# The combine product of a soft mixture of experts in plain fp32, with its operands held once

**Profile.** One profiled execution on the slowest core, in us unless ns is written; L12 is line 12 of the kernel. 1 busy time (PEld: TensorE's weight loads), 2 busy tenths in 40 slices (PEclk: granted clock), 3 DMA queues, 4 the chain that ended last, 5 costly groups with the idle time before them and its releaser, 6 DMA issues.

```text
span 1418.3 us, 24292 instructions
## 1 busy us (share of the span) xinstructions
PE 1319.1 (93%) x8077; PEld 1130.7 (80%) x8077; DVE 955.8 (67%) x1871; ACT 821.7 (58%) x1643; POOL 393.2 (28%) x315
## 2 busy tenths in 40 slices
PE   5878989999998889999999898999999798999998
PEld 4767658898897658888898666888889665888888
DVE  6667767677757776778767675877784776443433
ACT  3145876665535776556544677566553588555552
POOL 0002124444301114445400213354510212444420
PEclk9889999999999999999999999999999999999999
DMA  4000014343200003434300003433400001333310
GB/s 156 23 1 1 1 50 137 125 129 111 72 31 1 1 30 126 128 114 130 96 8 24 0 1 109 133 118 115 128 22 31 1 0 53 108 92 100 98 40 31
DMA packets 90384, 94.80 MB, mean 67 GB/s; under 512 B 6804, under 2 KB 82120, under 8 KB 90312
## 3 DMA queue, kind: packets, MB, share of 16 engines
q1 hardware_dynamic: 90312, 93.90, 21.6%
HBM read 86.03 MB, written 4.21 MB: 64 GB/s over the span
## 4 chain that ended last, share of the span: by engine, by line
PE 83%; DVE 9%; ACT 4%; issue 2%; SPq 1%; DMA 1%; DVEq 0%; ACTq 0%
PE ps L488 24%; PE ps L490 23%; PE ps L489 23%; PE ps L493 7%; PE ps L703 6%; PE ps L507 2%; DVE dT L1536 1%; ACT dT L1022 1%; ACT d L860 0%; DVE sm L1429 0%; DVE mx L1431 0%; DVE v_lo L1205 0%; DVE xT_lo L1205 0%; DVE slot_lo L1546 0%; DVE yT_lo L1205 0%
## 5 line engine op out<-in xcount | busy, mean ns | idle before, releaser
L488 PE MATMUL ps<-w_hi,hT_lo 128*128 128x256 f32 x1024 | 293.0, 286 | 0.7
L490 PE MATMUL ps<-w_hi,hT_hi 128*128 128x256 f32 x1024 | 289.5, 283 | 0.0
L489 PE MATMUL ps<-w_lo,hT_hi 128*128 128x256 f32 x1024 | 289.1, 282 | 0.0
L1050 ACT ACTIVATE ps<-ps,b1T 128x512 f32<-128x512 f32 x256 | 167.9, 656 | 130.1 <-PE ps L490 129.9
L439 POOL TENSOR_TENSOR w_lo<-w_in,w_hi 128x512 fp32r<-128x512 f32 x128 | 165.0, 1290 | 252.7 <-ACT w_hi L860 252.6
L444 POOL TENSOR_TENSOR w_lo<-w_in,w_hi 128x512 fp32r<-128x512 f32 x128 | 165.9, 1296 | 241.6 <-DVE w_hi L1560 241.6
L1205 DVE TENSOR_TENSOR hT_lo<-ps,hT_hi 128x512 fp32r<-128x512 f32 x256 | 173.9, 687 | 78.4 <-ACT hT_hi L860 69.6
L488 PEld LDWEIGHTS ps<-w_hi,hT_lo 128*128 128x128 f32 x1024 | 195.2, 191 | 22.1 <-DVE eo_f L1567 11.1
L488 PE MATMUL ps<-slot_hi,w_lo 128*128 (+1 forms) x512 | 204.5, 399 | 2.6 <-DVE slot_lo L1546 2.6
L489 PEld LDWEIGHTS ps<-w_lo,hT_hi 128*128 128x128 f32 x1024 | 195.3, 191 | 9.7
L490 PE MATMUL ps<-slot_hi,w_hi 128*128 (+1 forms) x512 | 201.9, 394 | 0.0
(11 more groups left out here) (272 smaller groups left out, 2619.0 us busy)
## 6 DMA issues: line engine op xcount, KB each, us to landing
w_in<-in_L_ffn_w_dram SPq DMA_DIRECT2D x256, 256.0 KB, 2.8
xrow<-in_x_dram SPq DMA_DIRECT2D x14, 768.0 KB, 4.8
b_b<-in_L_ffn_b_dram SPq DMA_DIRECT2D x32, 128.0 KB, 3.0
out_dram<-hres SPq DMA_DIRECT2D x16, 256.0 KB, 2.0
gray<-gray SPq DMA_DIRECT2D x28, 112.0 KB, 2.3
x_p<-in_x_dram SPq DMA_DIRECT2D x2, 768.0 KB, 4.8
sn_n<-n_L_ffn_slot_embeds_dram SPq DMA_DIRECT2D x1, 1024.0 KB, 9.2
gray<-gray SPq DMA_DIRECT2D x28, 15.0 KB, 2.1
```

What stands on the lines that cost most here:

```text
L488: nc.tensor.matmul(o, w_lo, x_hi, start=first, stop=False, skip_group_check=shared)
L489: nc.tensor.matmul(o, w_hi, x_lo, start=False, stop=False, skip_group_check=shared)
L490: return nc.tensor.matmul(o, w_hi, x_hi, start=False, stop=last, skip_group_check=shared)
L1050: nc.scalar.activation(bank(k), bank(k), ACT.Gelu, bias=b1T[:, bass.ds(e * J + j, 1)])\
```

**Starting point.**

| | us |
|---|---|
| time, median of 3 runs (1416.65 to 1418.51) | 1418.27 |
| the profiled execution: its own time | 1420.2 |
| its span | 1418.3 |
| TensorE matmul busy | 1319.1 (93%) |
| VectorE busy | 955.8 (67%) |
| ScalarE busy | 821.7 (58%) |
| the three groups of combine matmuls, busy (256 matmuls each) | 73.8, 72.4, 72.2 |
| TensorE idle at the transposes of `cexp`, ended by `cT_lo` (4 times) | 6.7 |
| idle of the weight loader ahead of the experts' loads for `w_hi,hT_lo`, ended by `eo_f` | 11.1 |

**Computes.**

```python
combine = softmax(logits.reshape(b, n, e * s), axis=-1)      # 257 tokens x 1024 slots
...
h = gelu(einsum('besd,edh->besh', slots, w1) + b1)
eo = einsum('besh,ehd->besd', h, w2) + b2                    # 8 experts x 128 slots x 256
out = einsum('bmd,bnm->bnd', eo.reshape(b, e * s, DIM), combine)
```

**Patch.** Expert outputs stay as fp32 in one tile `eo`, which lies where `slot_hi` lay; the weights stay as fp32 in `cT`, as ScalarE copies them from PSUM. The rounding and subtraction of both go, with their semaphores, and each of the 16 products of an image is one fp32 matmul in place of three fp32r matmuls.

```diff
-        slot_hi = keep("slot_hi", [P, E, 2 * W], f32r)
+        slot_hi, = phase(("slot_hi", [P, E, 2 * W], f32r))
+        eo = keep("eo", [P, E, 2 * W])
...
             def comb_cT(g, b, k):
                 if b >= 1:
-                    pe.wait_ge(cT_split, (g * G + b - 1) * E // 2 + k + 1)
+                    pe.wait_ge(cT_copied, (g * G + b - 1) * E // 2 + k + 1)
...
             def comb_out(g, b):
-                pe.wait_ge(cT_split, (n + 1) * E // 2)
+                pe.wait_ge(cT_copied, (n + 1) * E // 2)
...
-                        m = mm3(bank(4 + c)[:, 0:NT], slot_hi[:, e, o:o + P], slot_lo[:, e, o:o + P],
-                                cT_hi[b % 2][:, e, :], cT_lo[b % 2][:, e, :], e == 0, e == E - 1)
+                        m = nc.tensor.matmul(bank(4 + c)[:, 0:NT], eo[:, e, o:o + P],
+                                             cT[b % 2][:, e, :], start=e == 0, stop=e == E - 1)
...
-            def expert_hi(g, e):
-                act.wait_ge(eo_summed, g * E + e + 2)
-                copy(slot_hi[:, e, :], eo_f[:, :]).then_inc(eo_rounded, 1)
...
-                    copy(cT_hi[b % 2][:, 2 * k:2 * k + 2, 0:NQ],
-                         bank(k).rearrange("p (e n) -> p e n", e=2)).then_inc(cT_rounded, 1)
+                    copy(cT[b % 2][:, 2 * k:2 * k + 2, 0:NQ],
+                         bank(k).rearrange("p (e n) -> p e n", e=2)).then_inc(cT_copied, 1)
...
-                nc.vector.tensor_tensor(eo_f[:, :].rearrange("p (b d) -> p b d", b=G), o,
+                nc.vector.tensor_tensor(eo[:, e, :].rearrange("p (b d) -> p b d", b=G), o,
...
-            def expert_lo(g, e):
-                dve.wait_ge(eo_rounded, g * E + e + 1)
-                lo(slot_lo[:, e, :], eo_f[:, :], slot_hi[:, e, :]).then_inc(eo_split, 1)
-
-            def comb_cT(g, b):
-                n = g * G + b
-                for k in range(E // 2):
-                    dve.wait_ge(cT_rounded, n * E // 2 + k + 1)
-                    lo(cT_lo[b % 2][:, 2 * k:2 * k + 2, 0:NQ], bank(k).rearrange("p (e n) -> p e n", e=2),
-                       cT_hi[b % 2][:, 2 * k:2 * k + 2, 0:NQ]).then_inc(cT_split, 1)
-
             def comb_cls(k):
-                nc.vector.tensor_copy(cT_hi[k][:, :, NQ:NT], ccls_hi[:, :, :])
-                nc.vector.tensor_copy(cT_lo[k][:, :, NQ:NT], ccls_lo[:, :, :]).then_inc(ccls_copied, 1)
+                nc.vector.tensor_copy(cT[k][:, :, NQ:NT], ccls[:, :, :]).then_inc(ccls_copied, 1)
```

More of the change, by code:

```diff
@@ L95, in vit_tower @@
         nlclsT = keep("nlclsT", [P, E])
-        ccls_hi = keep("ccls_hi", [P, E, 2], f32r)
-        ccls_lo = keep("ccls_lo", [P, E, 2], f32r)
+        ccls = keep("ccls", [P, E, 2])
         rcls = keep("rcls", [P, 1])
-        slot_hi = keep("slot_hi", [P, E, 2 * W], f32r)
+        slot_hi, = phase(("slot_hi", [P, E, 2 * W], f32r))
+        eo = keep("eo", [P, E, 2 * W])
         slot_lo = keep("slot_lo", [P, E, 2 * W], f32r)
@@ L169, in vit_tower @@
             ("d", [P, 2, R, M // 2], f32), ("yd", [P, 2, R, D], f32))
-        w1_lo, w1_hi, hT_hi, hT_lo, w2_hi, w2_lo, eo_f, xrow, gray = phase(
+        w1_lo, w1_hi, hT_hi, hT_lo, w2_hi, w2_lo, _, xrow, gray = phase(
             ("w1_lo", [P, J // 2, C, 2 * P], f32r), ("w1_hi", [P, J // 2, C, 2 * P], f32r),
             ("hT_hi", [P, RING, W], f32r), ("hT_lo", [P, RING, W], f32r),
-            ("w2_hi", [P, 2, 2, D], f32r), ("w2_lo", [P, 2, 2, D], f32r), ("eo_f", [P, 2 * W], f32),
+            ("w2_hi", [P, 2, 2, D], f32r), ("w2_lo", [P, 2, 2, D], f32r), ("eo_gap", [P, 2 * W], f32),
             ("xrow", [P, CH, R * D], f32), ("gray", [P, R + 2, XW], f32))
-        _, cT_hi0, cT_hi1, cT_lo1, oT, fcls, _, cT_lo0 = phase(
+        _, cT0, cT1, _, oT, fcls, _, _ = phase(
             ("next_x", [P, 2, R * D + 2 * C * NT], f32),
-            ("cT_hi0", [P, E, NT], f32r), ("cT_hi1", [P, E, NT], f32r), ("cT_lo1", [P, E, NT], f32r),
-            ("oT", [P, 2, C, NT], f32), ("fcls", [G, D], f32), ("gap", [P, 696], f32), ("cT_lo0", [P, E, NT], f32r))
-        cT_hi, cT_lo = (cT_hi0, cT_hi1), (cT_lo0, cT_lo1)
+            ("cT0", [P, E, NT], f32), ("cT1", [P, E, NT], f32), ("cT_gap1", [P, E, NT], f32),
+            ("oT", [P, 2, C, NT], f32), ("fcls", [G, D], f32), ("gap", [P, 696], f32), ("cT_gap0", [P, E, NT], f32))
+        cT = (cT0, cT1)
         ps = ctx.enter_context(nc.psum_tensor("ps", [P, 8 * 512], f32))
@@ L280, in vit_tower @@
         eo_summed = sem("eo_summed")
-        eo_rounded = sem("eo_rounded")
-        eo_split = sem("eo_split")
         crinv_ready = sem("crinv_ready")
@@ L285, in vit_tower @@
         cT_ready = sem("cT_ready")
-        cT_rounded = sem("cT_rounded")
-        cT_split = sem("cT_split")
+        cT_copied = sem("cT_copied")
         outT_ready = sem("outT_ready")
@@ L747, in comb_out @@
                 n = g * G + b
-                pe.wait_ge(cT_split, (n + 1) * E // 2)
+                pe.wait_ge(cT_copied, (n + 1) * E // 2)
                 if b == 0:
                     pe.wait_ge(ccls_copied, g * 2 + 1)
-                    pe.wait_ge(eo_split, (g + 1) * E - 1)
+                    pe.wait_ge(eo_summed, (g + 1) * E)
                 if b == 1:
@@ L758, in comb_out @@
                         if b == 0 and c == 0 and e == E - 1:
-                            pe.wait_ge(eo_split, (g + 1) * E)
+                            pe.wait_ge(eo_summed, (g + 1) * E + 1)
                         o = b * D + c * P
-                        m = mm3(bank(4 + c)[:, 0:NT], slot_hi[:, e, o:o + P], slot_lo[:, e, o:o + P],
-                                cT_hi[b % 2][:, e, :], cT_lo[b % 2][:, e, :], e == 0, e == E - 1)
+                        m = nc.tensor.matmul(bank(4 + c)[:, 0:NT], eo[:, e, o:o + P],
+                                             cT[b % 2][:, e, :], start=e == 0, stop=e == E - 1)
                     m.then_inc(outT_ready, 1)
@@ L846, in group @@
                 if not last:
-                    pe.wait_ge(cT_split, (g + 1) * G * E // 2)
+                    pe.wait_ge(cT_copied, (g + 1) * G * E // 2)
                     attn_xT(g + 1, 0)
@@ L920, in _ @@
             act.wait_ge(act_setup, 14)
-            copy(ccls_hi[:, :, 0], cexpT[:, :]).then_inc(act_setup, 1)
+            copy(ccls[:, :, 0], cexpT[:, :]).then_inc(act_setup, 1)
             edge_abs(0, 1, acc_sbuf[0])
@@ L1177, in experts @@
                             comb_cT(g, 0)
-                        expert_hi(g, e)
                 tile(0, 1, False)
@@ L1287, in _ @@
             nc.vector.memset(xcls_lo[:, :, :].bitcast(f32), 0.0)
-            nc.vector.memset(ccls_hi[:, :, :].bitcast(f32), 0.0)
-            nc.vector.memset(ccls_lo[:, :, :].bitcast(f32), 0.0)
+            nc.vector.memset(ccls[:, :, :], 0.0)
             dve.wait_ge(const_loaded, 16 * 10)
@@ L1377, in _ @@
             dve.wait_ge(act_setup, 15)
-            lo(ccls_lo[:, :, 0], cexpT[:, :], ccls_hi[:, :, 0]).then_inc(dve_setup, 1)
+            dve.sem_inc(dve_setup, 1)
             dve.wait_ge(dve_setup, 9)
@@ L1710, in experts @@
                             comb_cls(0)
-                            comb_cT(g, 0)
                         else:
@@ L1715, in experts @@
                             conv_tap(t, 2, acc_bank, link)
-                        expert_lo(g, e)
                         if not last and not odd:
@@ L1734, in group @@
                 for b in range(G):
-                    if b < G - 1:
-                        comb_cT(g, b + 1)
                     if b == 0 and not last:
```

**Estimate beforehand.** The prediction took TensorE to bound the combine stage. From 1418.3 us, it added 17 for the longer products and subtracted 9 for the shorter entries, giving about 1426.5 us, with a range of 1419 to 1433.

**Outcome.** Slower: a run takes 0.94% more time than it did.

| | before | after |
|---|---|---|
| time, median (us) | 1418.1 (1416.65 to 1418.51, 4 runs) | 1433.84 (1429.27 to 1434.3, 4 runs) |
| ratio after / before, 95% interval | | 1.0094 (1.0078 to 1.011) |
| profiled execution: span (us) | 1418.3 | 1432.3 |
| TensorE busy | 1319.1 | 1335.6 |
| VectorE busy | 955.8 | 873.5 |

The kernel became slower by 0.9%. VectorE lost 82 us of work and ScalarE 25, and none of it shows in the time; TensorE gained 16.5 us. The median lies 0.84 us above the upper end of the predicted range; the ratio, applied to the time of before, gives 1429 to 1434.

The account below looks back on a forecast made before the run.

Parts of the forecast that it names:

- The product gets longer by 17 us: Combine stage on TensorE: each image's product takes 6.9 us, 1.06 us more, so 16 images add 17 us on the path.
- The entry gets shorter by 2.2 us a group, 9 us in all: Before each group's first combine product: ScalarE's copies alone release banks, the product starts 2.2 us earlier, four groups return 9 us.
- The roundings and subtractions that go for the experts give nothing: VectorE and ScalarE work removed at the experts lies beside busy TensorE, so its removal gives no time.
- The strongest way to the other side: At the experts: relieved VectorE and ScalarE also remove the weight loader's 11.1 us idle until the sum; time 1415.5 us; doubted.

**Why the prediction was nearly right, and where it fell short.**

The main cause of the slowdown is the fp32 product: one image's combine product takes TensorE 6.98 us in place of 5.85, 1.13 us more on the path for each of 16 images, 18.1 us. With three fp32r matmuls put back in its place, the products of the residuals left out and all waits of the new kernel kept, the time fell to 1412.93 us, 0.5% under the kernel before (ratio 0.9948, 0.9931 to 0.9965), and an image's product to 5.83 us.

- *The product gets longer by 17 us.* Right, and slightly too small: 18.1 us. The rate was read from another fp32 product of the same kernel, 0.43 us for an instruction of 512 columns, two to a product; at 258 columns an instruction took 0.218 us (6.98 / 32), where 0.216 was forecast. The Trainium skill, in "FP8 and Floating Point Precision", section "TensorE Precision Notes", says that true FP32 makes four passes through the array. The trace is consistent with that but does not show the passes: a product has two instructions there and takes 0.436 us for 258 columns, which would be 0.109 us for each of four passes. An estimate by that page's count of passes alone, four in place of three, would be 4/3 of 5.85, 7.8 us. The measured 6.98 us is less, and it decides: an fp32r matmul of 258 columns takes 0.122 us (5.85 / 48), more than a quarter of an fp32 product.
- *The entry gets shorter by 2.2 us a group, 9 us in all.* Right: 10.1 us from the first transposes of the combine weights to the first combine product became 7.8 in each of four groups, 9.3 us together. With VectorE's subtraction and TensorE's wait for it put back, and nothing else, a wait of 1.56 to 1.61 us before the transposes returned, the entry took 10.0 to 10.7 us, and the time rose from 1.0094 to 1.0163 of the kernel before (1443.91 us), part of it by a lower granted clock in two groups.
- *The roundings and subtractions that go for the experts give nothing.* Right as to the work removed: VectorE lost 82 us of busy time and ScalarE 25, and the experts did not gain. But the prediction took the experts' time as unchanged, and this is the step that failed: the experts became slower, by 3.3 us over four groups. The prediction left out that the expert's sum, which was written to a fixed tile, now goes to an address computed from the loop's counter. At 24 boundaries between experts a register operation of about 70 ns stands between VectorE's wait and the sum, the sum frees the banks for the next expert's first matmul, and TensorE starts that one 0.12 us later (0.54 us behind the matmul ahead of it, in place of 0.42), 2.9 us in all; the other 0.4 us no run took apart. Two runs show it from both sides: with the sum back in a fixed tile the distance is 0.42 us again, and with nothing but a computed address for the sum (and its readers) added to the kernel before it is 0.54 us. That kernel was 0.26% slower (ratio 1.0026, 1.0011 to 1.0041), 3.7 us, of which a lower granted clock in two groups' combine may be a part.
- *The strongest way to the other side: VectorE and ScalarE, relieved, take away the loader's 11.1 us of waiting for the sum.* It did not come; that wait grew to 14.0 us, by the 2.9 us of the same 24 boundaries.

The forecast sum was +8 us. By the two traces the difference is 14.0 us: +18.1 from the products, -9.3 from the entry, +3.3 from the experts, and about 1.9 us more, half of it elsewhere in the combine stage and half in set-up, attention and dispatch, which no run took apart. The median of 1433.84 us lies 0.84 us above the range that was given (1419 to 1433); the direction was right, the forecast 0.6 of the measured size, and the missing experts' term is the largest part of the shortfall.

**What to carry to other kernels.**

Replacing three fp32r matmuls by one fp32 matmul was no saving on this TensorE-bound path (0.436 us for 258 columns against 0.366): time an fp32 product from one that the kernel already has, by starts, and set against it only the idle time of TensorE that the change ends, not the work that vanishes on engines off the path. Look at where a result is now written, not only at what was removed: here a destination indexed by a loop's counter put a register operation behind the wait, and as that instruction frees banks for the bound engine, the delay of 0.12 us was paid at 24 boundaries. Here the early release of the banks was worth 9.3 us, more than the address cost (3.3) and half of what the dearer product took (18.1).

**What the runs showed of the hardware that was not expected.**

- A write by VectorE to an address taken from a loop counter, for which TensorE waited, cost TensorE 0.12 us a turn; the trace shows a register operation of 46 to 81 ns on VectorE's queue, not counted as busy time of the engine. What the rest of the 0.12 us is, no row shows.
- TensorE's clock sometimes fell behind a pause of under 2 us. With VectorE's subtraction of the combine weights, and the wait for it, put back into the kernel after, TensorE idled 1.61 us ahead of the transposes of the second group's combine; the granted clock was 1.00 from 722 to 725 us, 0.50 (the lower level, 1.2 GHz) from 726 to 729, and the product took 7.91 us in place of 6.98. In the first group the same 1.61 us left the product at 6.98. Three of the traces have such a pause (1.56 to 1.69 us) in all four groups: the clock fell behind it in two groups of this one, in two of the kernel before with the sum at a computed address, and in none of the kernel before itself. In the three traces without the pause the first product kept its time in all twelve groups. What decides between the groups with a pause stays open.
- One kernel's executions differ by more than the term of 3 us that was sought: the kernel before took 1416.9 to 1423.74 us in one session. Part of it arises before the first group: the kernel after and the one with that subtraction put back have the same program up to there, and in their profiled executions the first attention product came at 90.1 us where the granted clock was 0.74 from 60 to 80 us, and at 86.1 us where it was 0.91. Distances between starts inside a stage are steadier (0.41 to 0.43 us at every boundary between experts of the kernel before) and settled what the times could not.
